# An adaLN transformer block on eight cores: attention values in one step, head sums on TensorE, thirty products of ones, and GpSimd's work in another order

## The chip, the cores and the metric

The program runs on all 8 cores of one Trainium2 chip. Each core computes 128 of the 1024 tokens and has its own copy of every weight. The time is device microseconds (us) of the slowest core, from many executions the median. A core's engines are TensorE (PE, with its weight loads shown apart as PEld), VectorE (DVE), ScalarE (ACT), GpSimd (POOL) and SyncE (SP), which here only issues the transfers.

## The reference

Only the parts that the kernel's stages answer to are shown; layer norm, the gates' floor and the two residual additions are as usual.

```python
mod = (_silu(L0_c) @ L0_wmod).reshape(1, 6, 1, -1)      # c: 1 x 256, wmod: 256 x 1536
sa, ca, ga, sb, cb, gb = (mod[:, i] for i in range(6))  # ga, gb: magnitude at least 0.25
h = layernorm(x) * (1 + ca) + sa                        # x: 1 x 1024 x 256
# attention: 16 heads of 16, keys and values shared by groups of 4 heads
qkv = h @ Wqkv + bqkv
scores = einsum('bqhd,bkhd->bhqk', q, k) / 16
out = einsum('bhqk,bkhd->bqhd', softmax(scores), v) @ Wout + bout
x = x + ga * out
h = layernorm(x) * (1 + cb) + sb
# 8 experts, the 2 of the largest logits weighted by a softmax
logits = h @ router_weight.T + router_bias
gate_up = einsum('th,ehj->etj', h, gate_up_proj) + gate_up_proj_bias
act = (clip(up, -7, 7) + 1) * min(gate, 7) * sigmoid(1.702 * gate)
x = x + gb * einsum('te,eth->th', scores, act @ down_proj + down_proj_bias)
```

## The kernel before, in words

Every engine has one program, written out by hand, and semaphores order them. Nothing is planned by a compiler: the order of the lines is the order of the work on each engine.

**First stage.** SyncE issues the transfers in one queue: `first` (c, an identity, some constants), two pairs of tiles of x, `wmod_a`, two more pairs of x, `wqkv`, the bias rows, then the expert biases (which wait for `bgu_zero`, L277), `wmod_b`, `wout` and the expert weights. TensorE waits for `first`, runs 7 products of the identity (`keep_warm`, L833, whose result nobody reads), waits for `wmod_a` and computes the four columns of shift and scale (`columns`, L827: each column is two float32 matmuls of one column, and each float32 matmul is two records in the trace). It then transposes the first four normalised tiles of x (`transpose_half`, L857), fills with 2 products, and waits until DVE and ACT have applied shift and scale (`modulate`, L595 and L418). `project_half` (L867) gives keys and values; then follow the other four tiles, the queries (L891), and the second `project_half`. DVE makes the statistics and adds the biases (L625, L631, L649); DVE and ACT split keys and queries into a high and a low part (L425, L432, L639, L654). GpSimd clears constants, takes 1/sqrt for each pair of tiles (L325), clears `qx`, the query rows, with one memset of 2048 columns behind the last pair (L332), and prepares the expert bias (L336 to L347).

**Maxima and attention.** For each head, TensorE computes scores in two halves of 512 keys (`half_scores`, L924) and DVE takes their maxima (`half_max`, L668). The maxima are written into `qx` (`split_shift`) and the query rows are transposed again (`shift_rows`, L943, in PSUM bank 7) and copied by ACT to `q_exp` (L466). Attention then goes by units: unit (u, part) is four heads (the first group in two parts) over eight key tiles kt. `unit_scores` (L956) gives keys x (4 heads x 128 tokens) in one of three banks, ACT takes the exponential (L475), and `values` (L971) multiplies four key tiles (a quad) by the values: four products with 32 columns of weights side by side, one for each key tile j, into rows 32j to 32j + 31 of bank 6. So bank 6 holds four partial sums. `values(quad, half)` does one half of the 512 columns. When a group's two quads are done, ACT copies bank 6 to `attn_raw` (`attention_out`, L483), TensorE transposes it (`head_rows`, L981, bank 7), DVE adds the four partial sums (L677), takes the reciprocal of the denominator (L679) and multiplies (L681, `normalise_heads`), and after two groups `attention_rows` (L987) transposes for the projection (L1000).

What TensorE does between two score tiles is the table `BETWEEN` (L47 to L58): for each unit, eight entries, one for each kt. The loop issues the scores of the next tile first and then the entry's steps:

```python
for n, (u, kt, part) in enumerate(order):
    if n + 1 < len(order):
        unit_scores(*order[n + 1])
    for what, *which in BETWEEN[u, part][kt]:
        steps[what](*which)
```

Bank 7 is shared by the steps shift, scale, norm and attnT: each waits on `misc_free` until the reader of the step before has let it go.

**Behind attention.** TensorE projects, holds itself busy with products (L833), DVE and GpSimd do the second layer norm (L564, L325, L575), and the router and the eight experts follow (L1065 to L1119). Meanwhile GpSimd has worked since the first exponentials on the low parts of the expert weights (`gu_low_part`, L368) and on the gates (L376 to L393); the last layer norm's 1/sqrt is the last instruction of its program.

Of the kernel before, what the change touches and what calls it, by code (L numbers as in the profile page):

```python
# [8 lines left out]
F32 = mybir.dt.float32  # L9
F32R = mybir.dt.float32r  # L10
ALU = mybir.AluOpType
# [5 lines left out]
P = 128  # L17
# [3 lines left out]
C = D // P  # L21
# [28 lines left out]
    (0, 1): ((("head", 7),), (), (), (("head", 8),), (("values", 0, 0),), (("shift", 1, 1), ("head", 9)), (("values", 0, 1),),  # L50
             (("head", 10),)),
    (1, 1): ((), (), (("head", 11), ("values", 1, 0), ("values", 1, 1)), (("head", 12),),
             (("shift", 2, 1), ("head", 13), ("norm", 0)), (("values", 2, 0),), (("head", 14),), (("values", 2, 1),)),
    (2, 1): ((("head", 15),), (("values", 3, 0),), (("values", 3, 1),), (), (("shift", 3, 1),), (("values", 4, 0),), (("norm", 1),),
             (("values", 4, 1),)),
    (3, 1): ((), (("values", 5, 0),), (("values", 5, 1),), (("residual",),), (("norm", 2),), (), (("values", 6, 0), ("attnT", 0)),
             (("values", 6, 1),)),
# [14 lines left out]
GU_AHEAD = 6  # L72


FIRST = C + P + EXPERTS + EXPERTS * EXPERTS
# [3 lines left out]
def adaln_block(nc, first, x, wmod_a, wmod_b, wqkv, rows, wout, rwt, bgu, bdown, wgu, wdown, out):  # L79

    with ExitStack() as ctx:
# [11 lines left out]
        lower = first_sb[:, C + P + EXPERTS:FIRST].rearrange("p (e j) -> p e j", e=EXPERTS)  # L93
        x_sb = sb("x_sb", [P, KT, D])
        w_mod_b = sb("w_mod_b", [P, C, 4 * D])
        w_qkv = sb("w_qkv", [P, C, QKV])
        rows_all = sb("rows_all", [P, ROWS])
# [22 lines left out]
        def w_down(e):  # L120
# [38 lines left out]
        summed = sb("summed", [P, HPG, HD + 1])  # L159
# [47 lines left out]
        q_zero, k_ones, v_ones, half_ready, bgu_zero, pick_ready = map(  # L207
            sem, ("q_zero", "k_ones", "v_ones", "half_ready", "bgu_zero", "pick_ready"))
# [15 lines left out]
        score_full, exp_done, pv_done, attn_evac, norm_step, attn_ready = map(  # L224
            sem, ("score_full", "exp_done", "pv_done", "attn_evac", "norm_step", "attn_ready"))
# [85 lines left out]
        def _(pool):  # L311
            nc.gpsimd.memset(minus_half[:, :], -0.5).then_inc(half_ready, 1)
            nc.gpsimd.memset(b_gu_raw[:, :], 0.0).then_inc(bgu_zero, 1)
# [15 lines left out]
            for tp in range(PAIRS):  # L329
                inverse_deviation(tp, slice(2 * tp, 2 * tp + 2))  # L330
                if tp == PAIRS - 1:
                    nc.gpsimd.memset(qx[:, :, :, :].bitcast(F32), 0.0).then_inc(q_zero, 1)  # L332


            pool.wait_ge(bgu_in, 2 * 16)
# [225 lines left out]
        def _(dve):  # L561
# [36 lines left out]

            dve.wait_ge(tanh_c, 1)
# [71 lines left out]
            def normalise_heads(u):  # L671

                dve.wait_ge(misc_full, misc_count(("norm", u)))
                if u:
                    dve.wait_ge(attn_ready, u)
                parts = ps[:, 7, :].rearrange("p (h j w) -> p h w j", j=4, w=VW)
                nc.vector.tensor_reduce(summed[:, :, :], parts[:, :, 0:HD + 1, :], AXIS_X, ALU.add).then_inc(misc_free, 1)  # L677
                dve.wait_ge(misc_free, misc_count(("norm", u)))
                nc.vector.reciprocal(rden[:, :], summed[:, :, HD]).then_inc(norm_step, 1)  # L679
                dve.wait_ge(norm_step, u + 1)  # L680
                nc.vector.tensor_tensor(attn[:, u, :, :], summed[:, :, 0:HD],  # L681
                                        rden[:, :].rearrange("p (h a) -> p h a", a=1).to_broadcast([P, HPG, HD]),
                                        ALU.mult).then_inc(attn_ready, 1)
# [139 lines left out]
        def _(pe):  # L823
# [6 lines left out]
            def keep_warm(bank, times):  # L830

                for _ in range(times):
                    nc.tensor.matmul(ps[:, bank, 0:P], ident, ident, start=True, stop=True)  # L833

            pe.wait_ge(first_in, 16)
            keep_warm(5, 7)
            pe.wait_ge(silu_ready, C)
            pe.wait_ge(mod_a_in, 16)
            for i in range(2 * C):
                last = columns(ps[:, 7, i:i + 1], w_mod_a, i * P)  # L840
            last.then_inc(mod_a_full, 1)

# [351 lines left out]
```

## Time and profile before

| | us |
|---|---|
| time, median of 3 runs (lowest, highest) | 99.18 (98.97, 99.31) |
| the profiled execution, its own time | 98.94 |
| its span on core 2, the slowest, first to last instruction | 97.2 |
| spans of the eight cores | 94.3 to 97.2 |
| PE busy on core 2 | 82.9 (85%) |
| DVE busy | 62.9 (65%) |
| ACT busy | 48.6 (50%) |
| POOL busy | 42.8 (44%) |

All rows in this document are of one profiled execution, of core 2 where nothing else is said, with times from the start of its span. Durations of matmuls are long because they overlap: the distance between the starts of two rows says what a group costs. A row of the timeline gives start, duration, engine, line, operation, what is written and read, how many instructions are merged in the row (x), and in brackets how long the engine had been idle and what ended that. The chain of waits is the way back from the last instruction to the first, at each step to what released it.

### The profile page before, as it was taken

What the parts mean: (1) busy time and instruction counts of PE and PEld (TensorE: products, weight loads), DVE (VectorE), ACT (ScalarE), POOL (GpSimd) and SP (SyncE); (2) the same over time, 40 slices, a digit from 0 to 9 for tenths busy, and PEclk for the clock granted to TensorE, in tenths of its full rate; (3) what the DMA queues carried; (4) which work ended last, traced back from release to release, by engine and by line L of the source; (5) the groups of instructions that cost most, each with busy time, mean ns of one, the idle gap of its engine ahead of it and who ended that gap; (6) DMA issues with size and microseconds to landing.
All of it is one profiled execution on the core that took longest, in us unless ns stands there. A gap on an engine that the chain in (4) does not pass through costs nothing.

```text
span 97.2 us, 1621 instructions; the slowest of 8 cores (94.3 to 97.2 us)
## 1 busy us (share of the span) xinstructions
PE 82.9 (85%) x525; PEld 63.4 (65%) x525; DVE 62.9 (65%) x170; ACT 48.6 (50%) x108; POOL 42.8 (44%) x46
## 2 busy tenths in 40 slices
PE   0670399999997999999999999994999999999970
PEld 0660499797985988555644546462898878688850
DVE  0243635799989889879998374787469494446221
ACT  5000401545467889989676989620132643328310
POOL 7320320699200478999999869596200000000000
PEclk9999999999999999999999999999999999999999
DMA  2699999964997800697000000000000000000001
GB/s 51 110 79 240 376 200 296 350 258 118 354 320 199 331 3 3 236 341 293 0 0 0 0 7 0 0 3 0 0 7 0 0 0 0 3 0 0 0 0 54
DMA packets 2648, 10.28 MB, mean 106 GB/s; under 512 B 440, under 2 KB 704, under 8 KB 1744
## 3 DMA queue, kind: packets, MB, share of 16 engines
q1 hardware_dynamic: 2640, 10.18, 34.0%
q8 instruction: 4, 0.07, 0.3%
q14 instruction: 4, 0.03, 0.1%
HBM read 10.05 MB, written 0.13 MB: 105 GB/s over the span
## 4 chain that ended last, share of the span: by engine, by line
PE 67%; DVE 11%; DMA 9%; ACT 7%; issue 2%; SPq 1%; DVEq 0%
PE ps L956 9%; DMA w_mod_a<-in_wmod_a 9%; PE ps L971 9%; PE ps L1119 7%; PE ps L924 5%; PE ps L827 4%; PE ps L1096 4%; PE ps L1097 4%; PE ps L1101 4%; PE ps L867 3%; PE ps L857 3%; DVE neg_half L668 3%; PE ps L833 2%; PE ps L981 2%; ACT probs L475 2%; DVE qx L654 2%
## 5 line engine op out<-in xcount | busy, mean ns | idle before, releaser
L668 DVE TENSOR_REDUCE neg_half<-ps 128x1 f32<-128x512 f32 x32 | 20.4, 684 | 2.4 <-PE ps L924 2.2
L475 ACT ACTIVATE probs<-ps 128x512 f32<-128x512 f32 (+1 forms) x40 | 19.2, 521 | 3.4 <-PE ps L956 3.0
L956 PE MATMUL ps<-queries,keys 128*128 128x512 f32 (+1 forms) x40 | 15.3, 417 | 0.2 <-ACT probs L475 0.2
L368 POOL TENSOR_TENSOR queries<-early,gu_high 128x512 fp32r<-128x512 f32 x8 | 10.8, 1372 | 2.4 <-DVE gu_high L692 2.4
L924 PE MATMUL ps<-keys,queries 128*128 128x512 f32 x32 | 11.5, 421 | 0.3 <-ACT queries L438 0.3
L833 PE MATMUL ps<-first_sb 128*128 128x128 f32 x48 | 8.4, 333 | 3.3 <-DMA first_sb<-in_first 3.3
L956 PEld LDWEIGHTS ps<-queries,keys 128*128 128x128 f32 x40 | 7.3, 188 | 6.0 <-issue 2.5
L325 POOL TENSOR_TENSOR rstd<-var_eps,minus_half 128x2 f32<-128x2 f32 (+1 forms) x5 | 3.7, 735 | 14.9 <-DVE var_eps L571 14.9
L833 PEld LDWEIGHTS ps<-first_sb 128*128 128x128 f32 x48 | 7.8, 244 | 3.4 <-DMA first_sb<-in_first 3.3
L971 PE MATMUL ps<-probs,v_op 128*32 128x256 f32 x128 | 9.6, 389 | 0.0
L368 POOL TENSOR_TENSOR gu_low_own<-gu_first,gu_high 128x512 fp32r<-128x512 f32 x4 | 5.1, 1283 | 9.0 <-ACT gu_high L489 9.0
L827 PE MATMUL ps<-silu_rep,w_mod_a 128*128 128x1 f32 x16 | 3.5, 351 | 4.5 <-DMA w_mod_a<-in_wmod_a 4.5
L539 ACT COPY probs<-ps 128x256 f32<-128x256 f32 x8 | 3.0, 372 | 7.8 <-PE ps L1110 7.7
L793 DVE SCALAR_TENSOR_TENSOR probs<-probs,ps 128x256 f32<-128x256 f32 x8 | 3.3, 417 | 5.4 <-ACT probs L532 5.4
L827 PEld LDWEIGHTS ps<-silu_rep,w_mod_a 128*128 128x128 f32 x16 | 3.5, 330 | 4.8 <-issue 4.8
L411 ACT ACTIVATE early<-x_sb,minus_mean,rstd 128x256 f32<-128x256 f32 x4 | 2.4, 599 | 8.2 <-DVE minus_mean L588 8.2
L924 PEld LDWEIGHTS ps<-keys,queries 128*128 128x128 f32 x32 | 5.8, 188 | 1.0 <-issue 0.5
L1096 PE MATMUL ps<-gu_high,keys 128*128 128x512 f32 x16 | 6.4, 401 | 0.0
L692 DVE CAST gu_high<-early 128x512 fp32r<-128x512 f32 x8 | 5.5, 736 | 0.0
L564 DVE BATCH_NORM_STATS2 stats<-x_sb 128x6 f32<-128x256 f32 x8 | 3.0, 417 | 3.8 <-DMA x_sb<-in_x 3.8
L971 PEld LDWEIGHTS ps<-probs,v_op 128*32 128x32 f32 x128 | 2.8, 108 | 4.0 <-ACT probs L475 2.1
L867 PEld LDWEIGHTS ps<-w_qkv,early 128*128 128x128 f32 x32 | 4.5, 224 | 1.1 <-ACT early L418 0.6
(141 smaller groups left out, 175.3 us busy)
## 6 DMA issues: line engine op xcount, KB each, us to landing
early<-in_wgu SPq DMA_DIRECT2D x3, 1024.0 KB, 5.8
x_sb<-in_x SPq DMA_DIRECT2D x4, 256.0 KB, 8.1
w_mod_b<-in_wmod_b SPq DMA_DIRECT2D x1, 1024.0 KB, 11.1
gu_first<-in_wgu SPq DMA_DIRECT2D x1, 1024.0 KB, 13.1
w_mod_b<-in_wdown SPq DMA_DIRECT2D x1, 1024.0 KB, 5.9
gu_first<-in_wdown SPq DMA_DIRECT2D x1, 1024.0 KB, 7.3
w_mod_a<-in_wmod_a SPq DMA_DIRECT2D x1, 512.0 KB, 9.0
w_qkv<-in_wqkv SPq DMA_DIRECT2D x1, 384.0 KB, 8.0
```

What stands on the lines that cost most here:

```text
L368: nc.gpsimd.tensor_tensor(gu_low[e][:, c, :], w_gu[e // 2][:, e % 2, c, :], gu_high[:, e, c, :].bitcast(F32), ALU.subtract).then_inc(gu_lo, 1)
L475: nc.scalar.activation(probs[:, quad % PROB_BUFS, kt % 4, cols], ps[:, MAX_BANKS + n % SCORE_BANKS, cols], ACT.Exp, scale=1.0 / HD).then_i ...
L668: nc.vector.tensor_reduce(neg_half[:, n, half:half + 1], ps[:, at % MAX_BANKS, :], AXIS_X, ALU.max, negate=True).then_inc(max_done, 1)
L692: nc.vector.tensor_copy(gu_high[:, e, c, :], w_gu[e // 2][:, e % 2, c, :]).then_inc(gu_hi_dve, 1)
L827: last = nc.tensor.matmul(col, w[:, c, at:at + P], silu_rep[:, c, 0:1], start=(c == 0), stop=(c == C - 1))
L833: nc.tensor.matmul(ps[:, bank, 0:P], ident, ident, start=True, stop=True)
L867: last = nc.tensor.matmul(ps[:, 4 + half, at:at + 2 * KV], hT[:, c, t * P:(t + 1) * P], w_qkv[:, c, D:QKV], start=(c == 0), stop=(c == C - 1))
L924: nc.tensor.matmul(ps[:, at % MAX_BANKS, :], q_max[:, g, i, :], k_op[:, g // 2, half * BLK:(half + 1) * BLK], start=True, stop=True).then_ ...
L956: nc.tensor.matmul(ps[:, MAX_BANKS + n % SCORE_BANKS, cols], k_op[:, u // 2, kt * P:(kt + 1) * P], q_exp[:, u, heads, :].rearrange("p i t ...
L971: last = nc.tensor.matmul(ps[j * VW:(j + 1) * VW, 6, cols], v_op[:, 4 * part + j, u, :], probs[:, quad % PROB_BUFS, j, cols], start=(part ...
L1096: nc.tensor.matmul(ps[:, bank, :], h2_high[:, c, :], gu_high[:, e, c, :], start=False, stop=False)
L1119: last = nc.tensor.matmul(ps[:, 0, 0:D], actT[:, e % 2, c, :], w_down(e)[:, c, :], start=False, stop=(e == EXPERTS - 1 and c == IC - 1))
```

## The change

- `values` takes a quad at once, 512 columns instead of twice 256, and the table puts it at one kt instead of two. The steps for quad 0 stand at kt 6 of unit (0, 1), quad 2 at kt 6 of (1, 1), quad 4 at kt 6 of (2, 1) behind norm 1, quad 6 at kt 6 of (3, 1) behind attnT 0.
- `head_rows` multiplies `attn_raw` by a constant `add_parts` (128 x 17) instead of transposing it. This adds the four partial sums on TensorE: four float32 matmuls of 17 columns instead of four transposes. DVE loses the addition and reads sums and denominators from PSUM; bank 7 is let go by its multiplication, no longer by the addition. `attn_ready` is gone; `misc_free` stands for it. The constant makes the transfer of `first` 17 columns wider.
- TensorE runs 30 products of a tile of ones, which DVE sets first, ahead of its wait for `first`, in place of 7 products of the identity behind it. One product goes between two columns of the modulation and two behind them, and 4 instead of 2 behind the first transposes. All products use the ones.
- GpSimd clears `qx` right at its start (ahead of `b_gu_raw`, for which SyncE's bias transfers wait), and starts the bias work (L336 to L347) only when TensorE has done the third half of the maxima's scores (`max_full`, 3).

```diff
@@ BETWEEN @@
-    (0, 1): ((("head", 7),), (), (), (("head", 8),), (("values", 0, 0),), (("shift", 1, 1), ("head", 9)), (("values", 0, 1),),
-             (("head", 10),)),
-    (1, 1): ((), (), (("head", 11), ("values", 1, 0), ("values", 1, 1)), (("head", 12),),
-             (("shift", 2, 1), ("head", 13), ("norm", 0)), (("values", 2, 0),), (("head", 14),), (("values", 2, 1),)),
-    (2, 1): ((("head", 15),), (("values", 3, 0),), (("values", 3, 1),), (), (("shift", 3, 1),), (("values", 4, 0),), (("norm", 1),),
-             (("values", 4, 1),)),
-    (3, 1): ((), (("values", 5, 0),), (("values", 5, 1),), (("residual",),), (("norm", 2),), (), (("values", 6, 0), ("attnT", 0)),
-             (("values", 6, 1),)),
+    (0, 1): ((("head", 7),), (), (), (("head", 8),), (), (("shift", 1, 1), ("head", 9)), (("values", 0),), (("head", 10),)),
+    (1, 1): ((), (), (("head", 11), ("values", 1)), (("head", 12),), (("shift", 2, 1), ("head", 13), ("norm", 0)), (),
+             (("head", 14), ("values", 2)), ()),
+    (2, 1): ((("head", 15),), (), (("values", 3),), (), (("shift", 3, 1),), (), (("norm", 1), ("values", 4)), ()),
+    (3, 1): ((), (), (("values", 5),), (("residual",),), (("norm", 2),), (), (("attnT", 0), ("values", 6)), ()),
@@ gpsimd @@
             nc.gpsimd.memset(minus_half[:, :], -0.5).then_inc(half_ready, 1)
+            nc.gpsimd.memset(qx[:, :, :, :].bitcast(F32), 0.0).then_inc(q_zero, 1)
             nc.gpsimd.memset(b_gu_raw[:, :], 0.0).then_inc(bgu_zero, 1)
...
                 inverse_deviation(tp, slice(2 * tp, 2 * tp + 2))
-                if tp == PAIRS - 1:
-                    nc.gpsimd.memset(qx[:, :, :, :].bitcast(F32), 0.0).then_inc(q_zero, 1)
+            pool.wait_ge(max_full, HALF_FIRST)
             pool.wait_ge(bgu_in, 2 * 16)
@@ vector @@
+            nc.vector.memset(warm[:, :], 1.0).then_inc(warm_ready, 1)
             dve.wait_ge(tanh_c, 1)
...
                 if u:
-                    dve.wait_ge(attn_ready, u)
-                parts = ps[:, 7, :].rearrange("p (h j w) -> p h w j", j=4, w=VW)
-                nc.vector.tensor_reduce(summed[:, :, :], parts[:, :, 0:HD + 1, :], AXIS_X, ALU.add).then_inc(misc_free, 1)
-                dve.wait_ge(misc_free, misc_count(("norm", u)))
-                nc.vector.reciprocal(rden[:, :], summed[:, :, HD]).then_inc(norm_step, 1)
+                    dve.wait_ge(misc_free, misc_count(("norm", u - 1)))
+                heads = ps[:, 7, 0:HPG * VW].rearrange("p (h w) -> p h w", w=VW)
+                nc.vector.reciprocal(rden[:, :], heads[:, :, HD]).then_inc(norm_step, 1)
                 dve.wait_ge(norm_step, u + 1)
-                nc.vector.tensor_tensor(attn[:, u, :, :], summed[:, :, 0:HD],
+                nc.vector.tensor_tensor(attn[:, u, :, :], heads[:, :, 0:HD],
                                         rden[:, :].rearrange("p (h a) -> p h a", a=1).to_broadcast([P, HPG, HD]),
-                                        ALU.mult).then_inc(attn_ready, 1)
+                                        ALU.mult).then_inc(misc_free, 1)
@@ tensor @@
-                    nc.tensor.matmul(ps[:, bank, 0:P], ident, ident, start=True, stop=True)
+                    nc.tensor.matmul(ps[:, bank, 0:P], warm[:, :], warm[:, :], start=True, stop=True)
+            pe.wait_ge(warm_ready, 1)
+            keep_warm(5, WARM_UP)
             pe.wait_ge(first_in, 16)
-            keep_warm(5, 7)
             pe.wait_ge(silu_ready, C)
             pe.wait_ge(mod_a_in, 16)
             for i in range(2 * C):
                 last = columns(ps[:, 7, i:i + 1], w_mod_a, i * P)
+                if i < 2 * C - 1:
+                    keep_warm(5, 1)
             last.then_inc(mod_a_full, 1)
+            keep_warm(5, 2)
...
             transpose_half(0)
-            keep_warm(5, 2)
+            keep_warm(5, 4)
...
-            def values(quad, half):
+            def values(quad):
                 u, part = divmod(quad, QUADS)
-                cols = slice(half * BLK // 2, (half + 1) * BLK // 2)
...
                 for j in range(4):
-                    last = nc.tensor.matmul(ps[j * VW:(j + 1) * VW, 6, cols], v_op[:, 4 * part + j, u, :],
-                                            probs[:, quad % PROB_BUFS, j, cols], start=(part == 0 and half == 0),
-                                            stop=(part == QUADS - 1 and half == 1))
-                if half:
-                    last.then_inc(pv_done, 1)
+                    last = nc.tensor.matmul(ps[j * VW:(j + 1) * VW, 6, :], v_op[:, 4 * part + j, u, :],
+                                            probs[:, quad % PROB_BUFS, j, :], start=(part == 0), stop=(part == QUADS - 1))
+                last.then_inc(pv_done, 1)
...
                 for i in range(HPG):
-                    last = nc.tensor.transpose(ps[:, 7, i * P:(i + 1) * P], attn_raw[:, u % 2, i * P:(i + 1) * P], ident)
+                    last = nc.tensor.matmul(ps[:, 7, i * VW:i * VW + SUMS], attn_raw[:, u % 2, i * P:(i + 1) * P], add_parts,
+                                            start=True, stop=True)
                 last.then_inc(misc_full, 1)
...
-                pe.wait_ge(attn_ready, 2 * (c + 1))
+                pe.wait_ge(misc_free, misc_count(("norm", 2 * c + 1)))
@@ host @@
+    add_parts = np.tile(np.eye(VW, SUMS, dtype=np.float32), (P // VW, 1))
```

## Rows read from the trace of the kernel before

**Rows 1.** Cores: span and mean granted TensorE clock

```profile
core 1: 94.3 us, clock 0.994
```

**Rows 2.** The chain of waits: start, us, engine and line

```profile
2.09 8.97 DMA w_mod_a<-in_wmod_a
...
11.20 3.54 PE ps L827 x16
14.74 1.82 PE ps L857 x8
...
17.62 2.79 PE ps L867 x16
20.42 0.97 PE ps L857 x8
...
33.02 0.79 PE ps L827 x8
...
43.35 0.73 PE ps L956 x3
...
47.15 0.59 ACT queries L466
...
60.54 0.44 PE ps L981 x4
...
69.80 1.11 PE ps L833 x10
```

**Rows 3.** Timeline of all engines, first stage

```profile
3.29 3.36 PE L833 MATMUL ps<-first_sb 128*128 128x128 f32 x14 [3.29 <-DMA first_sb<-in_first]
...
18.71 1.80 POOL L332 MEMSET qx<- 128x2048 f32 x1
...
18.88 1.78 DVE L575 TENSOR_SCALAR early<-x_sb,mean_var,rstd 128x256 f32<-128x256 f32 x1
...
20.91 0.41 DVE L631 TENSOR_TENSOR v_op<-ps,rows_all 128x256 f32<-128x256 f32 x1
...
22.44 2.02 PE L867 MATMUL ps<-w_qkv,early 128*128 128x128 f32 x16 [0.20 <-ACT early L418]
...
23.75 1.26 POOL L347 TENSOR_TENSOR b_gu<-b_gu_raw,w_mod_a 8x512 fp32r<-8x512 f32 x1
...
26.84 0.47 PE L924 MATMUL ps<-keys,queries 128*128 128x512 f32 x1 [0.28 <-ACT queries L438]
```

**Rows 4.** Core 7, windows: us, busy PE PEld DVE ACT POOL, granted clock, DMA share, GB/s

```profile
7.00:10.00 3.00, 0.00 (x0) 0.00 (x0) 1.11 (x6) 0.00 (x0) 0.00 (x0) 0.86 0.93 259
10.00:12.00 2.00, 1.36 (x7) 1.40 (x7) 1.42 (x7) 1.20 (x2) 0.85 (x1) 0.50 1.07 338
```

**Rows 5.** All L654 instructions: ns min/median/max, first and last start

```profile
L654 DVE TENSOR_TENSOR qx<-q_f,qx x4: 210/417/1285, 23.1 to 25.0; 128x64 fp32r<-128x64 f32 x4
```

**Rows 6.** Timeline of PE, attention loop

```profile
44.48 1.07 PE L971 MATMUL ps<-probs,v_op 128*32 128x256 f32 x16
45.48 0.50 PE L956 MATMUL ps<-queries,keys 128*128 128x512 f32 x1
...
52.01 0.64 PE L971 MATMUL ps<-probs,v_op 128*32 128x256 f32 x8
52.58 0.50 PE L956 MATMUL ps<-queries,keys 128*128 128x512 f32 x1
53.00 0.64 PE L971 MATMUL ps<-probs,v_op 128*32 128x256 f32 x8
```

**Rows 7.** The chain of waits, behind attention

```profile
64.49 0.64 PE ps L981 x4
...
65.16 0.45 DVE summed L677
...
65.85 1.29 DVE attn L681
```

**Rows 8.** Timeline of POOL, behind its last low part

```profile
69.61 0.57 POOL L325 TENSOR_TENSOR rstd<-var_eps,minus_half 128x1 f32<-128x1 f32 x1 [2.57 <-DVE var_eps L571]
```

More of the change, by code:

```diff
@@ L72 @@
 GU_AHEAD = 6
-FIRST = C + P + EXPERTS + EXPERTS * EXPERTS
+WARM_UP = 30
+SUMS = HD + 1
+FIRST = C + P + EXPERTS + EXPERTS * EXPERTS + SUMS
 ROWS = QKV + D + EXPERTS
@@ L92, in adaln_block @@
         expert_rows = first_sb[:, C + P:C + P + EXPERTS]
-        lower = first_sb[:, C + P + EXPERTS:FIRST].rearrange("p (e j) -> p e j", e=EXPERTS)
+        lower = first_sb[:, C + P + EXPERTS:FIRST - SUMS].rearrange("p (e j) -> p e j", e=EXPERTS)
+        add_parts = first_sb[:, FIRST - SUMS:FIRST]
         x_sb = sb("x_sb", [P, KT, D])
@@ L96, in adaln_block @@
         w_qkv = sb("w_qkv", [P, C, QKV])
+        warm = sb("warm", [P, P])
         rows_all = sb("rows_all", [P, ROWS])
@@ L158, in adaln_block @@
         attn_raw = sb("attn_raw", [P, 2, BLK])
-        summed = sb("summed", [P, HPG, HD + 1])
         rden = sb("rden", [P, HPG])
@@ L205, in adaln_block @@
         down_in = [sem(f"down_in{i}") for i in range(2)]
-        q_zero, k_ones, v_ones, half_ready, bgu_zero, pick_ready = map(
-            sem, ("q_zero", "k_ones", "v_ones", "half_ready", "bgu_zero", "pick_ready"))
+        warm_ready, q_zero, k_ones, v_ones, half_ready, bgu_zero, pick_ready = map(
+            sem, ("warm_ready", "q_zero", "k_ones", "v_ones", "half_ready", "bgu_zero", "pick_ready"))
         tanh_c, silu_step, silu_ready, mod_a_full, mod_a_ready, mod_b_full, mod_b_ready = map(
@@ L223, in adaln_block @@
             sem, ("max_full", "max_done", "max_joined", "shift_hi", "shift_lo", "misc_full", "misc_free", "q_exp_ready"))
-        score_full, exp_done, pv_done, attn_evac, norm_step, attn_ready = map(
-            sem, ("score_full", "exp_done", "pv_done", "attn_evac", "norm_step", "attn_ready"))
+        score_full, exp_done, pv_done, attn_evac, norm_step = map(
+            sem, ("score_full", "exp_done", "pv_done", "attn_evac", "norm_step"))
         proj_full, x1_ready = map(sem, ("proj_full", "x1_ready"))
@@ L1043, in _ @@
                     steps[what](*which)
-            values(QUADS * G - 1, 0)
-            values(QUADS * G - 1, 1)
+            values(QUADS * G - 1)
             pe.wait_ge(max_done, HALVES * H)
@@ L1171 @@
     shared = {
-        "first": np.concatenate([c_col, np.eye(P, dtype=np.float32), pick, lower], axis=1),
+        "first": np.concatenate([c_col, np.eye(P, dtype=np.float32), pick, lower, add_parts], axis=1),
         "wmod_a": np.ascontiguousarray(wmod[:, :, 0:2 * D]),
```

## The prediction

> **What bounds the kernel now.** I read the view of the cores first. Core 2 is the slowest with 97.2 us, core 1 the fastest with 94.3 [rows 1]. The chain of waits of core 2 starts with the transfer of w_mod_a, which lands at 2.09 + 8.97 = 11.06, and the columns start at 11.20 [rows 2]. On core 1 the timeline has them start at 8.30: 2.9 us earlier, and its span is 2.9 us shorter. So what stands behind w_mod_a goes to the end undiminished, on every core, and the core whose w_mod_a comes last sets the time. After it the chain is almost all TensorE up to attention's end, with DVE for the first maxima and ACT from 35.2 to 39.6. The reader should see three things there.
>
> First, the same work has two prices. The sixteen records of the columns cost 3.54, or 0.22 each; eight such records at 33.02 cost 0.79, or 0.10 each. Eight transposes cost 1.82 at 14.74 and 0.97 at 20.42 [rows 2]. Sixteen records of L867 cost 2.79 at 17.62 [rows 2] and 2.02 at 22.44, and the records of the products cost 3.36 / 14 = 0.24 at 3.29 [rows 3] against 1.11 / 10 = 0.11 at 69.80 [rows 2]. That is TensorE at its lower level (1.2 GHz) up to about 19 us. Core 2's own row says 1.000 throughout, but core 7 shows the fall: 0.86 on average from 7 to 10, then 0.50 [rows 4]. A mean of 0.86 means full up to 9.2. Its seven products had run from 2.8 to 6.0, so they brought the clock up, and it fell 3 us after they ended, before the columns.
>
> Second, in the same stage GpSimd holds DVE back. One normalisation (L575) takes 1.78 where its like takes 0.41, beside the memset of qx (18.71, 1.80) [rows 3]. One of the four subtractions of L654 takes 1.285 against 0.210 for the shortest [rows 5], beside L347 (23.75, 1.26) [rows 3].
>
> Third, in the attention loop each visit to `values` has a fixed cost. One of 8 records goes from 52.01 to 52.58, one of 16 from 44.48 to 45.48 [rows 6]: 0.43 for 8 records and 0.14 for the visit. A score tile between two visits takes 0.42 (52.58 to 53.00) [rows 6], one of three in a row 0.73 / 3 = 0.24 [rows 2]. So a visit costs 0.14 + 0.18 = 0.32 beside its work. The timeline has 13 visits (eleven of 8 records, one of 16, one of 24: 128 in all).
>
> **The change, part by part, against the profiled execution's 98.94.**
>
> *First stage.* DVE should set the ones at about 0.8 us, so the 60 records begin at about 1.0 (an estimate: ACT's first instruction is at 0.7). At 0.24 low and 0.11 high, and up by 5.9, they take 20 low and 40 high records and end at 10.3. They end before 11.2 if the clock is up by 7.7. I take it to be up for the columns, since core 7's stayed up for 3 us without work, and the gap here is 1 to 2 us.
> - Columns with three products between: 16 x 0.10 + 6 x 0.11 + 0.14 of latency = 2.40 for 3.54: -1.14.
> - Two products behind them, ahead of the transposes: 4 x 0.11 = +0.44. DVE's copies of shift and scale and its next statistics lie beside them.
> - Transposes 0.97 for 1.82: -0.85.
> - The 4 products behind them are 0.9 us, inside the wait for `modulate` (1.1 from the transposes' end to 17.62): nothing. At the lower level they would be 1.9 and cost 0.8.
> - First projection 2.02 for 2.79: -0.77.
> - The second transposes (0.97) are unchanged, but with everything 2.3 us earlier they stay so only because the memset is gone: the third pair's normalisation then ends about 0.8 before TensorE asks for it. With the memset left there, it would end 0.5 after.
> - At 26.84 TensorE waits 0.28 for ACT's queries [rows 3], which hang on DVE behind L654. Without L347 beside it that path loses 1.07 (1.285 to 0.21), more than its lead: -0.28, and no more, because then TensorE's own transposes and columns are last.
> Sum: -2.6. The bounds are -3.0 (both levels' latencies counted too) and, with the clock up late, the rivals' below.
>
> *GpSimd's order.* `first` grows by 17 columns, 8.7 KB of 10.28 MB: nothing. The memset goes to the start, where nothing waits for GpSimd before the first variance (about 6.5 us; the constants end at 3.3 and will at 5.1), and SyncE reaches the bias transfers at 7.1, behind `bgu_zero`'s 3.1. The five bias instructions (4.5 us from 20.49 to 25.01) move behind the third half of the maxima, at about 26, and end at 30.6. Queued behind them is the first low part, which would be asked for at about 30.3: 0.3 late, and absorbed where it then waits 0.72 and 0.34 for ACT. At the end GpSimd waits 2.57 for the last variance [rows 8], more than attention and its end can take from it. The DVE work beside the moved instructions is reductions. Nothing, with up to 0.3 of a loss.
>
> *Values in one step.* Visits go from 13 to 7: 6 x 0.32 = -1.9. The work in them is the same columns; a record of 512 is taken at twice one of 256. The nearest rows, 16 records at 1.00, bound it above at that; below, a record might cost what it does now, which would be 0.4 less for each of eight quads, but the pace of 0.054 is a quarter of 256 columns' 0.215 (L1119: 0.86 for 4), so columns are what is paid for.
> *Head sums.* Eight records with 128 columns of weights, at 0.10 like the columns' [rows 2], for four transposes of 0.44 [rows 2]: +0.36, three times in the loop, +1.1.
> *New waits in the loop.* Norm 1 stands behind the copy of the third shift by ACT (0.59 like the one at 47.15 [rows 2]), and quad 4's first half no longer stands between: 0.4 more. Behind it quad 4 adds up to a stretch of 1.9 us in which ACT uses up its three banks, and the scores behind it wait 0.1 to 0.3 for exponentials; attnT 0 waits 0.2 for DVE's multiplication, which now frees bank 7. Against this DVE's norms are some 0.9 shorter, which takes heads 14 and 15 off TensorE's way. Together +0.4.
> Loop: -1.9 + 1.1 + 0.4 = -0.4, between -1.2 and +0.8 (the waits doubled and ACT starved behind each of the four moved quads).
>
> *Behind attention.* The chain there is 0.64 for the transposes, 0.45 for the addition, the reciprocal, and 1.29 for the multiplication [rows 7], because GpSimd subtracts low parts beside it; its like alone is 0.21 [rows 5]. With its first operand in PSUM it is no longer held: L631, with one operand in PSUM, takes 0.41 beside a working GpSimd [rows 3], its usual time. So +0.36 (sums), -0.47 (addition and its step), -1.04 (1.29 to 0.25), and +0.1 because the eight records of products behind the sums then end last: -1.05, between -1.25 and 0 (still held: below). The Trainium skill (VectorE: DVE Perf Modes, The TRN2 errata) gives VectorE 120 cycles of fixed cost from PSUM against 58 from SBUF; by that the two instructions are 0.13 us longer and the time 0.13 higher. No run so far shows these two from PSUM.
>
> Sum: 98.94 - 2.6 - 0.4 - 1.05 = 94.9. The profiled execution is 0.24 below the median shown, so I expect a median of 95.1.
>
> **The rivals.**
> - *The clock falls behind the columns.* Columns -1.14, but two products +0.96, four products +0.8, transposes no gain, -0.28, and the projection between 0 and -0.77: the first stage gives -0.4 to +0.3, the rest -1.45: a median of 97.3 to 98.1, and nearer 97.3, since the four products and the projection are what could bring it up again. For it: core 7 at 0.50 through columns and transposes alone. Against: products now stand in every gap. One core of eight is enough. 0.11.
> - *The clock is low when w_mod_a arrives (slower).* One mechanism: the 30 products end, the clock falls in the gap, and every added product is paid at 0.24. Columns 16 x 0.22 + 6 x 0.24 against 3.54: +1.42; +0.96; +0.8; -0.28: +2.9, less 1.45: a median of 100.6. It decides from +1.45 on, which is when the columns and the transposes both run low. For it: the fall in core 7. Against: a gap of 1 to 2 us, not 3. If instead the clock came up too late the products would run over w_mod_a's arrival; that needs it low past 7.7. Together 0.06.
> - *The loop gives nothing back.* ACT is late behind each long visit, and bank 7's order costs more than counted: +0.8 for -0.4: a median of 96.3. For it: ACT already waits for scores in short pieces, so it has no store. 0.13.
> - *The multiplication is still held*, or products and sums fill what it frees: the change would not do what it says behind attention (1.04 back): a median of 96.2. 0.05.
> - *As forecast*: 0.65, on its own 94.0 to 96.0.
>
> **How the numbers follow.** A measurement of this kernel can tell about 0.3% (0.3 us) from no change. Only the second rival is slower. Same needs a first stage without gain and a bad loop: 0.02. Faster: 0.92. The range starts at 93.9, which is the forecast with the loop at its best (-1.2) and the other two 0.4 better together, and ends at 97.6, so that it holds the lower half of the first rival. It leaves out its upper half, the slower rival, and the corners where everything is at its best.
>
> **What would show it.** Right: 60 records from 1.0 to about 10.3, the last ones 0.11 apart; columns and products in 2.3; the first maxima's scores at about 24.2 instead of 26.84; L575 at 0.41 four times, L654 at 0.2 each; 7 visits with 1.0 for eight records of 512; L981's line with eight records in 0.8; the multiplication at 0.25 behind attention. Wrong: columns at 0.22 each; scores at 26 or later; the loop from score tile to projection as long as before; the multiplication at 1.3. The forecast fails as a whole if the slowest core is set by something that starts before w_mod_a lands.

## The result, and the profile after

| | before | after |
|---|---|---|
| time, median (lowest, highest), us | 99.25 (98.97, 108.62), 4 runs | 95.87 (95.71, 97.08), 4 runs |
| the profiled execution | 98.94 | 95.71 |
| its slowest core | core 2, 97.2 | core 3, 93.9 |
| spans of the eight cores | 94.3 to 97.2 | 92.5 to 93.9 |

The ratio is 0.975, between 0.970 and 0.979: faster by 2.5%. The forecast was 95.1, and 94.9 for the profiled execution, so 0.8 of the gain did not come. In the run of 108.62, as in one run each of experiments 7 (105.44) and 12 (105.86), a die had been slowed as a whole; the ratios, here and below, leave such runs out, and runs over 1.5% above the fastest of their kernel, so that they can differ from the quotient of the medians.

The view of the cores, after, beside [rows 1]:

```profile
core 1: 92.7 us, clock 1.000
...
core 3: 93.9 us, clock 0.995
core 4: 92.5 us, clock 1.000
```

Core 3 is the one whose w_mod_a came last, as core 2 was. Its chain of waits (start, us, engine and line; compare [rows 2] and [rows 7]):

```profile
2.08 8.61 DMA w_mod_a<-in_wmod_a
...
10.82 0.58 PE ps L826 x4
11.40 0.33 PE ps L832 x2
...
13.41 0.55 PE ps L832 x4
13.96 0.89 PE ps L860 x8
...
15.91 2.04 PE ps L870 x16
...
49.29 1.04 PE ps L973 x8
...
50.84 0.60 ACT probs L475
51.44 0.58 ACT queries L466
...
52.06 1.06 PE ps L981 x8
53.13 1.00 PE ps L973 x8
54.13 0.44 PE ps L959
...
54.59 0.61 ACT probs L475
...
61.42 0.59 ACT attn_raw L483
...
62.15 1.04 PE ps L981 x8
63.19 0.99 PE ps L832 x8
64.17 0.12 PE ps L988
```

The lines have moved by a few: L826 are the columns, L832 the products, L860 the transposes, L870 the projection, L959 the score tiles, L973 `values`, L981 the head sums. The reader should see three things. The transposes take 0.89 for 1.82 and the projection 2.04 for 2.79, so TensorE is at its upper level (2.4 GHz). Between 49 and 56 the chain leaves TensorE for ACT twice; the chain of before does so once in its loop behind the first exponentials, for the copy of the queries at 47.15 [rows 2], and that copy stands in the chain of after as well, at 43.95. And behind attention no VectorE piece is left between the sums and L988: the products are last there.

The timeline of all engines, after, first stage, beside [rows 3]:

```profile
0.76 1.80 POOL L313 MEMSET qx<- 128x2048 f32 x1
...
1.04 8.46 PE L832 MATMUL ps<-warm 128*128 128x128 f32 x60 [1.04 <-DVE warm L599]
...
17.16 0.41 DVE L575 TENSOR_SCALAR early<-x_sb,mean_var,rstd 128x256 f32<-128x256 f32 x1
...
20.55 0.82 DVE L655 TENSOR_TENSOR qx<-q_f,qx 128x64 fp32r<-128x64 f32 x4
...
23.89 0.49 PE L927 MATMUL ps<-keys,queries 128*128 128x512 f32 x1
```

The sixty records end at 9.50 (9.5 to 10.3 on the eight cores, for a forecast of 10.3). The normalisation that took 1.78 beside the memset takes 0.41, and the four subtractions take 0.82 together. The first maxima's scores start at 23.89, for a forecast of 24.2.

**Five stretches.** To put the 3.3 us in their places I cut the span of each slowest core at five rows of its timelines:

| stretch, us | before, core 2 | after, core 3 | change | forecast |
|---|---|---|---|---|
| start to the columns | 11.20 | 10.82 | -0.38 | none |
| columns to the first maxima's scores (S) | 15.64 | 13.07 | -2.57 | -2.6 |
| those scores to the first shift's transposes | 4.59 | 4.50 | -0.09 | none |
| from there to ACT's copy of the last group (L) | 32.33 | 33.03 | +0.70 | -0.4 |
| from there to the second projection (B) | 4.20 | 3.25 | -0.95 | -1.05 |
| the rest | 29.24 | 29.23 | -0.01 | none |

On all eight cores S is 12.99 to 13.17, L 33.03 to 33.05 and B 3.24 to 3.25, so these are properties of the kernel. The first row is not: w_mod_a came 0.38 earlier on the slowest core, by chance (within one execution the columns' start varies by 1.4 among the cores after, and by 2.9 before). The experiments are read by S, L and B too, because the times of whole executions scatter more, for a reason given below.

### The profile page after: what moved, and what is told of

Read it like the earlier page. It is cut to its first block, busy times and chain, and to the rows that moved or that the text cites. A ratio compares the mean times of both kernels' runs of the same rounds, so it can differ in the third digit from the quotient of the medians.

```text
span 93.9 us, 1639 instructions; the slowest of 8 cores (92.5 to 93.9 us)
## 1 busy us (share of the span) xinstructions
PE 86.4 (92%) x537; PEld 67.1 (71%) x537; DVE 58.5 (62%) x167; ACT 48.0 (51%) x108; POOL 42.8 (46%) x46
## 4 chain that ended last, share of the span: by engine, by line
PE 69%; DMA 9%; ACT 9%; DVE 7%; issue 2%; SPq 1%; DVEq 0%
DMA w_mod_a<-in_wmod_a 9%; PE ps L973 8%; PE ps L959 8%; PE ps L1119 7%; PE ps L832 5%; PE ps L927 4%; PE ps L870 4%; PE ps L981 4%; PE ps L1096 4%; PE ps L1101 4%; PE ps L1097 4%; DVE neg_half L669 4%; ACT probs L475 4%; PE ps L826 3%; PE ps L1065 2%
## 5 line engine op out<-in xcount | busy, mean ns | idle before, releaser
L475 ACT ACTIVATE probs<-ps 128x512 f32<-128x512 f32 (+1 forms) x40 | 18.7, 526 | 4.5 <-PE ps L959 4.5
L832 PE MATMUL ps<-warm 128*128 128x128 f32 x108 | 15.6, 299 | 1.0 <-DVE warm L599 1.0
L832 PEld LDWEIGHTS ps<-warm 128*128 128x128 f32 x108 | 14.4, 211 | 1.1 <-DVE warm L599 1.0
L959 PE MATMUL ps<-queries,keys 128*128 128x512 f32 (+1 forms) x40 | 14.1, 411 | 0.4 <-ACT probs L475 0.4
L959 PEld LDWEIGHTS ps<-queries,keys 128*128 128x128 f32 x40 | 7.1, 188 | 7.6 <-ACT probs L475 4.2
L973 PE MATMUL ps<-probs,v_op 128*32 128x512 f32 x64 | 8.3, 603 | 0.0
L1096 PE MATMUL ps<-gu_high,keys 128*128 128x512 f32 x16 | 6.4, 400 | 0.0
L981 PEld LDWEIGHTS ps<-first_sb,attn_raw 128*128 128x128 f32 x32 | 3.9, 191 | 1.6 <-ACT queries L466 0.9
L1101 PE MATMUL ps<-gu_high,keys 128*128 128x512 f32 x16 | 5.0, 394 | 0.0
L336 POOL TENSOR_SCALAR b_gu_raw<-b_gu_raw 40x256 f32<-40x256 f32 x1 | 0.9, 854 | 8.8 <-PE ps L927 8.8
L527 ACT ACTIVATE probs<-ps 128x256 f32<-128x256 f32 x8 | 3.1, 388 | 3.0 <-PE ps L1101 3.0
```

The source lines that it names most:

```text
L475: nc.scalar.activation(probs[:, quad % PROB_BUFS, kt % 4, cols], ps[:, MAX_BANKS + n % SCORE_BANKS, cols], ACT.Exp, scale=1.0 / HD).then_i ...
L832: nc.tensor.matmul(ps[:, bank, 0:P], warm[:, :], warm[:, :], start=True, stop=True)
L959: nc.tensor.matmul(ps[:, MAX_BANKS + n % SCORE_BANKS, cols], k_op[:, u // 2, kt * P:(kt + 1) * P], q_exp[:, u, heads, :].rearrange("p i t ...
L973: last = nc.tensor.matmul(ps[j * VW:(j + 1) * VW, 6, :], v_op[:, 4 * part + j, u, :], probs[:, quad % PROB_BUFS, j, :], start=(part == 0), ...
L981: last = nc.tensor.matmul(ps[:, 7, i * VW:i * VW + SUMS], attn_raw[:, u % 2, i * P:(i + 1) * P], add_parts, start=True, stop=True)
L1096: nc.tensor.matmul(ps[:, bank, :], h2_high[:, c, :], gu_high[:, e, c, :], start=False, stop=False)
```

## The experiments

Times are medians. They ran in three groups, each on one chip with runs of the kernel before, whose medians were 99.10 (1 to 4), 98.97 (5, 6, 7 and 10) and 99.19 (8 and 12 to 14). There is no 9 and no 11.

**1. `values` in halves again**, with the old table of steps, everything else as changed.

```diff
-            values(QUADS * G - 1)
+            values(QUADS * G - 1, 0)
+            values(QUADS * G - 1, 1)
```

> The kernel after with values in halves again (the old table, 13 visits), everything else as after. Measure: the loop L, from the start of the first shift's transposes to ACT's copy of the last group's sums (32.3 us before, 33.0 after). Theory 1 (a visit costs 0.32 as counted, and long visits bring 1.3 to 1.5 us of waits with them): L about 33.5, time 96.3. Theory 2 (a visit costs nearly nothing, so there was little to gain, and the head sums alone made the loop longer): L 33.0, time 95.9. Theory 3 (the long visits' waits are larger than what they save): L 32.7 or less, time 95.5.

Measured: L 33.76 to 33.82, B 3.24 to 3.25; 98.56, ratio 0.985 (0.975 to 0.995; in four of the five runs the clock of a core fell, see below). So the one step is worth 0.75 us with the head sums beside it, where my sum had -1.9 + 0.4 = -1.5.

**2. Transposes and DVE's addition again**, everything else as changed.

```diff
-                    last = nc.tensor.matmul(ps[:, 7, i * VW:i * VW + SUMS], attn_raw[...], add_parts, ...)
+                    last = nc.tensor.transpose(ps[:, 7, i * P:(i + 1) * P], attn_raw[...], ident)
```

> The kernel after with transposes and DVE's addition again, values in one step. Theory 1: the loop falls by three times 0.44, L 31.7, and the stretch behind attention (from ACT's last copy to the second projection's end) goes back from 3.25 to about 4.2: time 95.6. Theory 2 with cheap sums (their records lie beside waits anyway): L 32.5 or more, time 96.3.

Measured: L 31.70 to 31.82, B 3.93 to 4.04; 97.10. The sums cost 1.28 in L and give 0.7 to 0.8 in B: taken alone they lose 0.5. PE's timeline of core 2, the step between attention's end and L990 (the transpose of the result):

```profile
62.66 0.63 PE L984 MATMUL ps<-first_sb,attn_raw 128*128 128x128 f32 x4 [0.17 <-ACT attn_raw L484]
...
65.18 0.30 PE L990 MATMUL ps<-first_sb,attn 128*128 128x128 f32 x1 [1.00 <-DVE attn L683]
```

and DVE's in the same stretch:

```profile
59.87 0.42 DVE L683 TENSOR_TENSOR attn<-summed,rden 128x64 f32<-128x64 f32 x1
...
63.32 0.44 DVE L679 TENSOR_REDUCE summed<-ps 128x68 f32<-128x272 f32 x1 [0.72 <-PE ps L984]
63.80 0.18 DVE L681 RECIPROCAL rden<-summed 128x4 f32<-128x4 f32 x1
64.01 1.02 DVE L683 TENSOR_TENSOR attn<-summed,rden 128x64 f32<-128x64 f32 x1
```

In the changed kernel the same two instructions read PSUM:

```profile
63.22 0.18 DVE L678 RECIPROCAL rden<-ps 128x4 f32<-128x4 f32 x1 [1.28 <-PE ps L981]
63.44 0.22 DVE L680 TENSOR_TENSOR attn<-ps,rden 128x64 f32<-128x64 f32 x1
```

The multiplication takes 0.22 for 1.02, and GpSimd is in a low part then, from 61.62 to 64.29. The Trainium skill (SBUF — State Buffer, SBUF: two separate sides) says that a VectorE instruction with two inputs in SBUF and a GpSimd instruction that reads SBUF exclude each other for a whole instruction. By that, the multiplication would be free with one input in PSUM, and the rows agree. The reciprocal takes 0.18 from either memory.

**3. The products of before**: seven behind `first`, two behind the transposes, none between the columns.

```diff
-            keep_warm(5, WARM_UP)
             pe.wait_ge(first_in, 16)
+            keep_warm(5, 7)
```

> The kernel after with 7 products behind the wait for first, none between the columns, 2 behind the transposes. Measure: S, from the start of the columns to the first half of the maxima's scores (15.6 before, 13.1 after). If the products are worth what the price of the two clock levels says: S 15.4, time 98.2. If most of the gain is GpSimd's order: S 14 or less, time 96.8.

Measured: 98.56 (97.99 to 99.13, ten runs), ratio 0.994 (0.991 to 0.997): 2.7 us slower than the changed kernel. S is 15.51 on the slowest core for 13.07. PE's timeline of that core:

```profile
3.90 3.33 PE L832 MATMUL ps<-warm 128*128 128x128 f32 x14 [3.90 <-DMA first_sb<-in_first]
11.16 3.54 PE L826 MATMUL ps<-silu_rep,w_mod_a 128*128 128x1 f32 x16 [3.94 <-DMA w_mod_a<-in_wmod_a]
```

The products end at 7.2, then come 3.9 us of nothing, and the columns take 0.22 each. The products carry 2.4 of the stage's 2.6 on such a core, and so most of the gain of the change.

**4. GpSimd's order of before**, memset and bias work both.

```diff
-            nc.gpsimd.memset(qx[...], 0.0).then_inc(q_zero, 1)
+                if tp == PAIRS - 1:
+                    nc.gpsimd.memset(qx[...], 0.0).then_inc(q_zero, 1)
...
-            pool.wait_ge(max_full, HALF_FIRST)
```

> The kernel after with GpSimd's old order: memset of qx behind the last pair, bias work ahead of the maxima. With the clock up the held normalisation should make TensorE wait about 0.5 in the second transposes, and the held subtractions put DVE last: S 14.2 to 14.6, time 97.1. Rival: only the 0.28 that TensorE waited before: S 13.4, time 96.2.

Measured: 98.30, ratio 0.982 (0.976 to 0.988). On the cores with the clock up S is 14.28 to 14.33, 1.2 to 1.3 more than after. The timeline of core 2:

```profile
16.20 1.80 POOL L332 MEMSET qx<- 128x2048 f32 x1
...
16.37 1.78 DVE L575 TENSOR_SCALAR early<-x_sb,mean_var,rstd 128x256 f32<-128x256 f32 x1
...
18.20 0.66 PE L860 MATMUL ps<-first_sb,early 128*128 128x128 f32 x4 [0.64 <-DVE early L575]
...
20.61 2.10 DVE L655 TENSOR_TENSOR qx<-q_f,qx 128x64 fp32r<-128x64 f32 x4
```

TensorE waits 0.64 for the held normalisation, and the four subtractions take 2.10 for 0.82. **8. The memset alone back** tells the two apart:

> The kernel after with only the memset of qx behind the last pair again; the bias work stays behind the third half of the maxima. With both moved back S was 14.3 on the cores whose clock held, against 13.05. If the memset is the half that TensorE feels (it holds L575 for 1.8 us ahead of the second transposes): S 13.6 or more. If the held subtractions of L655 are all of it: S 13.1.

Measured: 97.62, ratio 0.982 (0.977 to 0.988); S 13.81 to 13.89 with the clock up. So the memset costs 0.8, and the bias work the other 0.4 to 0.5.

**5. Only the last group summed on TensorE**; the three sums inside the loop are transposes again.

```diff
+                    if u == G - 1:
                         last = nc.tensor.matmul(...)
+                    else:
+                        last = nc.tensor.transpose(...)
```

> The kernel after with head sums on TensorE only for the last group; groups 0 to 2 are transposed and added by DVE. If the sums in the loop are paid on TensorE record by record and the last one's gain is its own: L 31.75 (as with transposes), behind attention 3.25 (as after), time 1.2 us under the kernel after where the clock holds. If the short norms of DVE were what let the loop run (their end frees bank 7): L 32.5 or more, and no gain.

Measured: L 31.71 to 31.77 and B 3.24 to 3.25, the better one of both kernels in each. The time is 96.97 all the same, ratio 0.978 (0.973 to 0.984): in each of its four runs a core with a granted clock of 0.96 or 0.98 was the slowest.

**6. Values ahead of the step that waits**: `values` 4 before norm 1, `values` 6 before attnT 0.

```diff
-... (("norm", 1), ("values", 4)), ...   (("attnT", 0), ("values", 6)), ...
+... (("values", 4), ("norm", 1)), ...   (("values", 6), ("attnT", 0)), ...
```

> The kernel after with two steps changed in place: values 4 ahead of norm 1, values 6 ahead of attnT 0. If TensorE waits there for ACT's copy of the shift (0.44) and for DVE's multiplication (0.22), the value products now cover it: L 32.4. If the loop is long because ACT has no scores while TensorE is in a long visit, the order within the visit changes nothing: L 33.0.

Measured: L 32.87 to 32.96, only 0.1 less; 98.95 over ten runs (96.11 in the one with the clock up on all cores; in the nine others it fell on one to four). TensorE no longer waits for ACT's copy of the queries, but for an exponential behind the next visit instead. **10. Both, 5 and 6:**

> e5 and e6 together. If both causes are separate: L 31.75 - 0.6 = 31.1, behind 3.25. If e6's wait is covered by shorter sums already: L 31.7.

Measured: 96.09 over five runs; L 31.39 to 31.45, 0.3 less than in 5, so the order is worth 0.1 to 0.3. Of the two steps through ACT in the chain after, one is left, on core 3:

```profile
50.38 1.00 PE ps L984 x8
51.38 0.59 PE ps L996 x4
51.96 0.25 PE ps L970
...
52.23 0.61 ACT probs L476
...
52.88 0.50 PE ps L970
```

**7. No products between the columns** and none right behind them.

```diff
-                if i < 2 * C - 1:
-                    keep_warm(5, 1)
             last.then_inc(mod_a_full, 1)
-            keep_warm(5, 2)
```

> The kernel after without the three products between the columns and the two behind them. Where the clock holds through the columns S falls by 5 products x 0.22 = 1.1, to 12.0. If the products are what holds it, it falls behind the columns on most cores (granted clock 0.50 there) and S is 14 or more on the slowest: time 97 or more.

Measured: 97.69 (96.17 to 105.44, four runs), ratio 0.976 (0.968 to 0.984). S is 11.90 to 12.54 on four cores, over half a microsecond better than after, but 13.11 to 13.12 on three (clock 0.982) and 14.75 on one (0.964).

**12 to 14. The clock behind the columns**, all three on the kernel of 10: 38 products first; two between the columns for one; none between or right behind them.

> The last sum on TensorE alone, values ahead (e10), and 38 products instead of 30. If the clock falls in the columns because TensorE has been idle between the products' end and w_mod_a: no core falls, S 13.05 on all, the columns start at 11.1 to 12.5 and the time is 94.8 to 95.3 with little spread. If the columns themselves let it fall: the late cores still fall (S 14.3 or more), and the time is 96.

> e10 with two products instead of one between two columns. If the columns themselves let the clock fall, denser products hold it: S 13.05 + 0.66 = 13.7 on all cores, no core under 0.99, time 94.9. If the idle time before them does it: S 15 on the late cores, time 96.7.

> e10 without the products between and behind the columns. In e7 S was 11.9 where the clock held and mostly 13.1 where it fell, because the fall came behind the columns and transposes. If that is the rule: time 94.3 to 95.0, no worse than e10. If falls are deeper or on more cores: 96 or more.

| | median (lowest, highest) | ratio | S, us | cores under 0.99 |
|---|---|---|---|---|
| 12: 38 first | 96.14 (95.23, 105.86) | 0.967 (0.962 to 0.972) | 12.99 to 13.06 | 1 of 40 |
| 13: two between | 95.09 (94.68, 98.11) | 0.959 (0.954 to 0.965) | 13.66 to 13.74 | 1 of 48 |
| 14: none | 96.11 (94.67, 96.50) | 0.961 (0.953 to 0.968) | 11.96 to 14.75 | 23 of 56 |

The last column counts cores over all executions (12 without the run of 105.86). In the profiles with 30 or 38 products, each core under 0.99 has columns, transposes or products behind them at the lower pace, and no other core has. PE's timeline of core 6 in 14, which held, and of core 5, which fell:

```profile
11.22 1.92 PE L837 MATMUL ps<-silu_rep,w_mod_a 128*128 128x1 f32 x16 [1.63 <-DMA w_mod_a<-in_wmod_a]
...
10.88 2.42 PE L837 MATMUL ps<-silu_rep,w_mod_a 128*128 128x1 f32 x16 [0.86 <-DMA w_mod_a<-in_wmod_a]
13.16 1.95 PE L868 MATMUL ps<-first_sb,early 128*128 128x128 f32 x8
```

The columns of core 5 start at the upper level (2.42, where 1.92 is the upper level throughout and 3.54 the lower), and the transposes behind them run at the lower one. The granted clock is 0.56 on average from 12 to 13, so it fell at about 12.1 (an estimate), inside the columns. In 13 one more product (two records) between two columns makes S 0.67 longer, and 1 core of 48 falls. That version, 13, beats both kernels: its ratio's interval lies below that of the change (0.970 to 0.979). Most of this is the loop of 10 (L 31.4 for 33.0). Against 12 and 14 the intervals overlap, so that 13 is the best of the three rests on the medians alone.

In 12 one core of 40 falls as well. Its columns start late on all eight cores, at 11.19 to 12.14, and none of them fell; core 2:

```profile
12.02 0.50 PE L837 MATMUL ps<-silu_rep,w_mod_a 128*128 128x1 f32 x4
```

Its products end at 11.3 to 12.2 and keep a landed w_mod_a waiting on most cores. That explains 0.6 of the 1.33 between the profiled executions of 12 (96.10) and 13 (94.77), whose slowest spans are 93.6 and 93.0. The rest lies outside the spans and was not explained.

## Why the prediction was right, and the step that failed

The mechanism and the direction held, and the time of 95.87 lies in the range; 95.71 is 0.8 above the 94.9 of the sum. The term that was mis-sized is the loop: -0.4 forecast, +0.70 measured. That the total missed by less than this 1.1 is luck: w_mod_a came 0.38 earlier on the slowest core than before. With the same arrival the profiled execution would be at 96.1 (an estimate), 1.2 above the sum.

**First stage (-2.6): -2.57.** Its terms, from the two chains:

| | forecast | measured |
|---|---|---|
| columns, the products between and behind them | -1.14 + 0.44 = -0.70 | 3.54 to 3.14: -0.40 |
| transposes | -0.85 | 1.82 to 0.89: -0.93 |
| wait for `modulate` | 0 | 1.06 to 1.06: 0 |
| first projection | -0.77 | 2.80 to 2.03: -0.77 |
| from there to the scores | -0.28 | 6.42 to 5.95: -0.47 |

In the chain of after a pair of product records between columns stands with 0.33 for my 0.22, the four records of a column behind it with 0.34 for my 0.40, and the two products at the end with 0.55 for my 0.44; with 0.04 on the first four records that is 0.30 too little in the sum. The release of DVE, and the transposes by 0.08, gave more than I had put down. The misses cancel, which is luck too. The 5.9 by which the clock was to be up had no row of before behind it: the products of core 7 run at 0.24 a record to their end, and its granted clock reads 1.00 from the start. From the ends at 9.5 to 10.3 and the two paces it came up at 4.5 to 5.9 (an estimate), so nothing hung on it. The release of DVE shows in experiments 4 and 8 as well: from my text the memset in its old place would cost 0.5 and the bias work 0.28, and they cost 0.8 and 0.4 to 0.5. "GpSimd's order: nothing" holds only for what is left behind the first stage: its last variance waits 2.03 for DVE for 2.57 [rows 8], and its low parts still wait 0.31 and 0.33 for ACT at 33.2 and 34.8.

**Behind attention (-1.05): -0.95.** The sums cost 1.04 for 0.64, the addition is gone, the multiplication is 0.22 for 1.29 [rows 7]. The product records end last, as forecast, but 0.5 after DVE's 63.66, for the 0.1 that I gave them. By the Trainium skill's figures (VectorE: DVE Perf Modes, The TRN2 errata) the two instructions that now read PSUM would be 0.13 us longer together (an estimate). The rows of experiment 2 and of after show 0.18 for the reciprocal from both memories and 0.22 for the multiplication from PSUM; from SBUF its shortest, on core 2 of before, took 0.225: the extra time is not seen here, and leaving it out of the sum was right.

**The loop (-0.4): +0.70.** I added up PE's timeline over L, each row from its start to the start of the next row, so that a wait counts to the row ahead of it (L's last 0.1 is not in it):

| us (core) | before (2) | halves, sums: 1 (4) | one step, transposes: 2 (2) | after (3) |
|---|---|---|---|---|
| `values` | 8.71 | 8.70 | 7.82 | 7.84 |
| 24 score tiles of 512 columns | 8.01 | 7.96 | 8.03 | 7.87 |
| three head sums | 1.12 | 2.53 | 1.35 | 2.72 |
| everything else | 14.36 | 14.43 | 14.43 | 14.46 |
| sum | 32.20 | 33.62 | 31.63 | 32.89 |

- *The visits themselves* were right: six fewer at 0.14 are 0.84, and 0.87 came. Eight records of 512 columns take 1.00, as 16 of 256 do.
- *The score tiles beside them* should have lost 6 x 0.18 = 1.08 and lost 0.14. This is the failed step. I had put new waits at 0.4, and they are 0.9 (1.08 - 0.14). Two places in PE's timeline of after hold 0.7 of it. Two tiles from 51.15 take 0.91, where two elsewhere take 0.57, because the head sums behind them wait for ACT's copy of the queries. And three tiles from 54.06 take 1.18 for 0.82, because the next one waits for ACT's exponential. My reading is that with fewer, longer visits the tiles come in bunches, so that ACT goes idle and then is late. ACT's timeline, after:

```profile
46.02 1.09 ACT L475 ACTIVATE probs<-ps 128x512 f32<-128x512 f32 x2 [0.98 <-PE ps L959]
48.14 2.07 ACT L475 ACTIVATE probs<-ps 128x512 f32<-128x512 f32 x4 [1.04 <-PE ps L959]
...
54.59 2.07 ACT L475 ACTIVATE probs<-ps 128x512 f32<-128x512 f32 x4 [1.10 <-PE ps L959]
```

  ACT waits three times about 1.0 for a tile, and right behind the last of these TensorE waits for the exponential at 54.59. The first of the three belongs to the head sums and not to the one step, since it stands in experiment 1, with halves, too:

```profile
45.60 0.60 ACT L478 ACTIVATE probs<-ps 128x512 f32<-128x512 f32 x1 [0.98 <-PE ps L962]
```

  With transposes (experiment 2) it is 0.48, while the second stays at 1.04 and the third is 0.70. With halves ACT waits 0.40 at a time in the place of the second. The rival "the loop gives nothing back" named this mechanism and priced it at +0.8 for -0.4; the loop came out at +0.70, 0.1 short of it.
- *The head sums* cost 1.60 more than before, not 1.1. On average they are 0.84 to 0.91 for eight records, where I took 0.80, for transposes that fill 0.37 to 0.45, where I took 0.44. This second mis-sized term is 0.5 of the loop's 1.1.
- *The shorter norms of DVE* brought nothing that a row shows: 0.45 in the chain of experiment 2, none in that of after, and yet L is shorter there.

**The first rival** (the clock falls behind the columns, "one core of eight is enough") did not set the median of the change, but it does happen: in the run of 97.08 core 1 has a granted clock of 0.982 and a span of 95.3, the others 92.9 to 93.8. Experiment 1 caught it in a profile. Core 7 (us, busy PE PEld DVE ACT POOL, granted clock, DMA share, GB/s):

```profile
11.00:12.00 1.00, 0.95 (x9) 0.98 (x9) 0.42 (x3) 0.60 (x1) 0.84 (x1) 1.00 1.05 418
12.00:13.00 1.00, 1.00 (x10) 1.00 (x10) 1.00 (x4) 0.60 (x1) 0.00 (x0) 1.00 0.95 287
13.00:13.50 0.50, 0.50 (x5) 0.50 (x4) 0.43 (x4) 0.00 (x0) 0.00 (x0) 0.57 0.79 176
13.50:16.50 3.00, 3.00 (x15) 3.00 (x16) 0.89 (x5) 0.00 (x0) 0.69 (x1) 0.50 0.88 245
16.50:18.00 1.50, 1.32 (x12) 1.16 (x11) 1.14 (x6) 0.78 (x1) 0.00 (x0) 1.00 1.00 326
```

and its PE timeline:

```profile
12.46 0.50 PE L829 MATMUL ps<-silu_rep,w_mod_a 128*128 128x1 f32 x4
...
13.18 0.86 PE L829 MATMUL ps<-silu_rep,w_mod_a 128*128 128x1 f32 x4
...
14.89 1.82 PE L863 MATMUL ps<-first_sb,early 128*128 128x128 f32 x8
```

The clock falls at about 13.1, inside the columns, and not after an idle stretch; it is back at 16.5, during the products behind the transposes. S is 14.72 there for 13.07, so the fall costs 1.65, on a core that starts late in any case. That is why most experiments have worse medians than their S, L and B would give.

Which cores fall, the eight profiles with 30 products ahead and one between the columns show (after, and experiments 1, 2, 4, 5, 6, 8, 10: 64 cores). Of the 17 cores whose columns start at 11.0 or later 14 fell; of the 47 that start earlier one did. The fall costs 0.8 to 1.7 in S on 13 of these 15 cores, and 2.9 and 3.1 on the other two. In the profile of after the latest start is 10.82. I had priced this rival at 2.2 to 2.9 in the first stage, which is too much for most cores. Its condition I had only in the gap behind the products, and with 30 products it is the late start that goes with the falls. But neither decides alone. Core 1 of experiment 10 fell with products until 10.86 and columns at 11.06, while core 3 of after held over 1.3 us of nothing. And all eight cores of experiment 12 start late and hold, with 38 products and no gap.

**The slower rival** (products at the lower level) did not occur: the products of after are done by 10.3 on every core, and also on the cores that fell the columns began at the upper level (the first four in 0.58). Core 5 of experiment 4, which fell at about 12 with three groups of columns still to come, had S at 17.41 for 14.3 and a span of 98.8: the nearest that a run came to it. **"Still held"** is refuted by the 0.22.

**What stays open.** What makes the clock fall was not found: three cores that start at 11.07 to 11.34 held, and so did those of experiment 12. How often cores fall also differs between kernels with the same first stage (1 of 32 in after, 21 of 80 in experiment 6), on different chips. That two products between the columns hold better than none is shown on one chip (1 of 48 against 23 of 56); that they hold better than one is only made likely. The kernel of 10 ran on another chip (9 of 40). That of 8, with one product between and another loop, ran on the same chip (6 of 32). In the profile of 13 all columns start before 11.0, where one product was nearly always enough. But in its other executions at least six cores started at 11.1 or later and held (an estimate: a span less the 82.1 that its profile has between the columns' start and the end). Of the 0.9 of new waits in the loop the order of the steps explains 0.1 to 0.3. That bunched tiles are behind the rest is read from ACT's timeline; no experiment shows it. A shorter run of products behind the last sums, which could give up to 0.5, was not tried.

## What to carry to other kernels

When work is taken off the engine that bounds a loop, price it only with the engine that feeds on it: here a saving of 1.9 us by the sum became 0.6 to 0.75 (with 0.4 of waits forecast), and the new waits end with ACT. A step that pays on the path at the end of a stage (head sums: 0.7 to 0.8 won) can cost more where it stands inside a full loop (0.43 each), so change only the place that pays. And products that hold the clock can be worth their own time where the core that sets the end starts its thin work late: 0.67 more of products left 1 fall in 48 cores and gave the lowest median here, 95.09, if not one clear of 12 and 14.

## What the runs showed of the hardware that I had not expected

- The granted clock can fall while TensorE is busy: on core 7 of experiment 1 from 1.00 to 0.50 at 13.1, with PE busy for 1.00 of every us from 12 on, in records of one column with one product (two records) after every four.
- A memset by GpSimd held a one-input VectorE instruction for its whole length: 1.78 for 0.41, in experiment 4 at another time than before, but again beside the memset.
- From the columns' start to the transposes it is 1.77 without products (core 5 of experiment 7) and 3.14 with five (after), 0.27 for each, while each second product that experiment 13 adds beside another costs 0.22. So going from one kind of work to the other and back costs about 0.05 (an estimate).
